# Spreading the experts' weights over the partitions with DMAs from a scratch row in memory

### Which function is being tuned?

```
x = x + xattn(layernorm(x), ctx, ctx)          # relu(q Wq), relu(k Wk), relu(v Wv), 16 heads, softmax
y = layernorm(x)
p = softmax(y @ router_w); w, idx = top_k(p, 4); w = w / sum(w)
h = gelu(y @ up_w[e]); o[e] = h @ down_w[e]    # all 8 experts, 128 -> 512 -> 128
x = x + sum over the 4 chosen experts of w * o[e]
```

### What was edited?

The transposed weights (8 experts x 512 tokens, now plain 32-bit floats that are not split in two) are stored to a scratch tensor in memory, one for odd and one for even groups; SyncE then loads for each expert its row of 512 weights into all 128 partitions of `wb`, which has two buffers. The store and the loads for experts 0 and 1 are issued at slot 4, that for expert e from 2 on at slot 4e, after the product of expert e - 2. `pick` and what builds it, the matmuls and the ScalarE copies of the spreading, and the splitting of the weights on VectorE are taken out. TensorE begins a bank of `p_y` after the product of expert e - 2. The diff, cut to its core:

```diff
         r_both = sb("r_both", [P, 2, E], F32R)
 
         ident = sb("ident", [P, P])
-        pick = sb("pick", [P, E, P], F32R)
         earlier = sb("earlier", [P, E, E])
         minus_half = sb("minus_half", [P, PAIRS])
         e_base = sb("e_base", [P, E])
...
         x1 = sb("x1", [P, 2, PAIRS, D])
         x2_hi = sb("x2_hi", [P, 2, TOK], F32R)
         x2_lo = sb("x2_lo", [P, 2, TOK], F32R)
-        wT = sb("wT", [P, TOK], F32R)
+        wT = sb("wT", [E, TOK])
+        w_dram = nc.dram_tensor("w_dram", [2, E, TOK], F32).ap()
 
         logit_max = sb("logit_max", [P, PAIRS])
         logits = sb("logits", [P, PAIRS, E])
...
         w_sum = sb("w_sum", [P, PAIRS])
         w_inv = sb("w_inv", [P, PAIRS])
         w_norm = sb("w_norm", [P, PAIRS, E])
-        w_round = sb("w_round", [P, PAIRS, E], F32R)
-        w_split = sb("w_split", [P, PAIRS, 2, E])
 
         h_full = sb("h_full", [P, NH, TOK])
 
         w_raw = h_full[:].rearrange("p a m -> p (a m)")[:, 0:3 * D].rearrange("p (i d) -> p i d", i=3)
         h_hi = sb("h_hi", [P, NH, TOK], F32R)
         h_lo = sb("h_lo", [P, NH, TOK], F32R)
-        wb = sb("wb", [P, TOK])
+        wb = sb("wb", [P, 2, TOK])
         prod = sb("prod", [P, 2, TOK])
         acc = sb("acc", [P, TOK])
 
...
                 sp.wait_ge(out_ready, g + 1)
                 sp.dma_start(o_v[g], o_sb[:]).then_inc(stored, 16)
 
+            def spread_weight(g, odd, e):
+
+                if e >= 2 or begun(g):
+                    sp.wait_ge(prod_ready, E * g + e - 1)
+                sp.dma_start(wb[:, e % 2, :], w_dram[odd, e:e + 1, :].broadcast_to([P, TOK])).then_inc(wb_loaded[e % 2], 16)
+
             def experts(g, odd, slot):
+                if slot == W_TURN + 2:
+                    sp.wait_ge(wT_ready, g + 1)
+                    sp.dma_start(w_dram[odd], wT[:]).then_inc(w_stored, 16)
+
+                    sp.wait_ge(w_stored, 16 * (g + 1))
+                    spread_weight(g, odd, 0)
+                    spread_weight(g, odd, 1)
+                if slot % CH == 0 and slot // CH >= 2:
+                    spread_weight(g, odd, slot // CH)
                 if slot == OUT + 1 and begun(g):
                     store(g - 1)
 
...
                     act.wait_ge(x2_turned, g + 1)
                     nc.scalar.copy(x2_hi[:, odd, :], p_t[:]).then_inc(x2_hi_ready, 1)
 
-            def spread_weight(g, e):
-
-                act.wait_ge(wb_made, E * g + e + 1)
-                if e or begun(g):
-
-                    act.wait_ge(prod_ready, E * g + e)
-                nc.scalar.copy(wb[:], p_y[:, (e + 1) % 2, :]).then_inc(wb_ready, 1)
-
             def experts(g, odd, slot):
-                if slot % CH == 2:
-                    if slot > CH:
-                        spread_weight(g, slot // CH - 1)
-                    elif begun(g):
-                        spread_weight(g - 1, E - 1)
                 if slot == W_TURN + 1:
 
+                    if begun(g):
+                        act.wait_ge(w_stored, 16 * g)
                     act.wait_ge(wT_turned, g + 1)
-                    nc.scalar.copy(wT[0:2 * E, :], p_m[0:2 * E, :]).then_inc(wT_ready, 1)
+                    nc.scalar.copy(wT[:], p_m[0:E, :]).then_inc(wT_ready, 1)
                 act.wait_ge(up_done, U * g + slot + 1)
                 if slot >= NH or begun(g):
 
...
                     nc.scalar.activation(h_hi[:, slot % NH, :], p_u[:, slot % 2, :], ACT.Gelu_apprx_tanh).then_inc(h_hi_act, 1)
 
             def drain(g):
-                spread_weight(g - 1, E - 1)
+                pass
 
             by_group(act, front, back, experts, drain)
 
...
                 for hp in range(2):
                     for r in range(PAIRS):
                         nc.vector.memset(v_rows[SEQ * hp:SEQ * (hp + 1), r, :, hp, DH * T:], 1.0).then_inc(v_zeroed, 1)
-                nc.vector.memset(f32(wT[:]), 0.0).then_inc(zeroed, 1)
-
-                dve.wait_ge(pool_const, 8)
-                nc.vector.tensor_copy(pick[:].rearrange("p e m -> p (e m)"), raw_pick()).then_inc(pick_ready, 1)
-                dve.wait_ge(pick_ready, 1)
-                dve.wait_ge(zeroed, 2)
-
-
+                dve.wait_ge(zeroed, 1)
...
                     nc.vector.tensor_tensor(w_norm[:], w_sel[:], w_inv[:].unsqueeze(2).broadcast_to([P, PAIRS, E]),
-                                            ALU.mult).then_inc(route_step, 1)
-                    dve.wait_ge(route_step, 6 * g + 6)
-                    nc.vector.tensor_copy(w_round[:], w_norm[:]).then_inc(round_done, 1)
-                    dve.wait_ge(round_done, g + 1)
-                    nc.vector.tensor_copy(w_split[:, :, 0, :], f32(w_round[:]))
-                    nc.vector.tensor_tensor(w_split[:, :, 1, :], w_norm[:], f32(w_round[:]), ALU.subtract).then_inc(weights_ready, 1)
+                                            ALU.mult).then_inc(weights_ready, 1)
 
             def weigh(g, e):
 
                 dve.wait_ge(down_done, U * g + CH * (e + 1))
-                dve.wait_ge(wb_ready, E * g + e + 1)
+                dve.wait_ge(wb_loaded[e % 2], 16 * (E // 2 * g + e // 2 + 1))
                 if e >= 2:
 
                     dve.wait_ge(acc_ready, (E - 1) * g + max(e - 2, 1))
                 elif begun(g):
 
                     dve.wait_ge(acc_ready, (E - 1) * g)
-                nc.vector.tensor_tensor(prod[:, e % 2, :], p_y[:, e % 2, :], wb[:], ALU.mult).then_inc(prod_ready, 1)
+                nc.vector.tensor_tensor(prod[:, e % 2, :], p_y[:, e % 2, :], wb[:, e % 2, :], ALU.mult).then_inc(prod_ready, 1)
 
             def residual(g, odd):
                 dve.wait_ge(out_turned, g + 1)
...
                 e, c = unit // CH, unit % CH
                 high_done(pe, g, unit)
                 low_done(pe, g, unit)
-                if c == 0 and (e or begun(g)):
-
-                    pe.wait_ge(wb_ready, E * g + e)
+                if c == 0 and (e >= 2 or begun(g)):
+
+                    pe.wait_ge(prod_ready, E * g + e - 1)
                 three(p_y[:, e % 2, :], dn_hi[:, e, c, :], dn_lo[:, e, c, :], h_hi[:, unit % NH, :], h_lo[:, unit % NH, :],
                       start=(c == 0), stop=(c == CH - 1)).then_inc(down_done, 1)
 
...
                 pe.wait_ge(acc_ready, (E - 1) * (g + 1))
 
                 turn(p_m, acc[:].rearrange("p (r m) -> p r m", r=PAIRS)).then_inc(out_turned, 1)
-
-            def spread_weight(g, e):
-
-                if e == 0:
-                    pe.wait_ge(wT_ready, g + 1)
-                if e or begun(g):
-
-                    pe.wait_ge(prod_ready, E * g + e)
-                nc.tensor.matmul(p_y[:, (e + 1) % 2, :], pick[:, e, :], wT[:], start=True, stop=True).then_inc(wb_made, 1)
 
             def experts(g, odd, slot):
                 first = not begun(g)
...
                     down(g, slot - LAG)
                 elif not first:
                     down(g - 1, U + slot - LAG)
-                if c == 1:
-                    if e:
-                        spread_weight(g, e - 1)
-                    elif not first:
-                        spread_weight(g - 1, E - 1)
                 if slot == W_TURN:
 
                     pe.wait_ge(weights_ready, g + 1)
                     for r in range(PAIRS):
-                        mm = nc.tensor.transpose(p_m[0:2 * E, r * P:(r + 1) * P],
-                                                 w_split[:, r, :, :].rearrange("p a e -> p (a e)"), ident[:])
+                        mm = nc.tensor.transpose(p_m[0:E, r * P:(r + 1) * P], w_norm[:, r, :], ident[:])
                     mm.then_inc(wT_turned, 1)
                 if slot == OUT and not first:
                     turn_out(g - 1)
...
             def drain(g):
                 for unit in range(U - LAG, U):
                     down(g - 1, unit)
-                    if unit == U - 2:
-                        spread_weight(g - 1, E - 1)
                 turn_out(g - 1)
 
             by_group(pe, front, back, experts, drain)
```

More of the change, by code:

```diff
@@ L192, in build @@
         w_split_done = sem("w_split_done")
-        pick_ready = sem("pick_ready")
         var_ready = [sem(f"var_ready_{k}") for k in (1, 2)]
@@ L233, in build @@
         wT_turned = sem("wT_turned")
-        round_done = sem("round_done")
         compared = sem("compared")
         wT_ready = sem("wT_ready")
-        wb_made = sem("wb_made")
-        wb_ready = sem("wb_ready")
+        w_stored = sem("w_stored")
+        wb_loaded = [sem(f"wb_loaded_{k}") for k in (0, 1)]
         up_done = sem("up_done")
@@ L258, in raw_weights @@
             return probs[:].rearrange("p r h k -> p (r h k)")
-        def raw_pick():
-            return h_full[:, 2:4, :].rearrange("p a m -> p (a m)")
         def raw_down():
@@ L418, in _ @@
         def _(pool):
-            sel = raw_pick().rearrange("p (e m) -> p e m", e=E)
             nc.gpsimd.memset(ident[:], 0.0).then_inc(pool_const, 1)
             nc.gpsimd.memset(earlier[:], 1.0).then_inc(pool_const, 1)
```

(24 more changed lines are left out.)

### What does the profiler show before the change?

One profiled execution on the slowest core, in us unless ns is written; L12 is line 12 of the kernel. 1 busy time (PEld: TensorE's weight loads), 2 busy tenths in 40 slices (PEclk: granted clock), 3 DMA queues, 4 the chain that ended last, 5 costly groups with the idle time before them and its releaser, 6 DMA issues.

```text
span 1242.4 us, 21307 instructions
## 1 busy us (share of the span) xinstructions
PE 1161.9 (94%) x5987; PEld 971.7 (78%) x5987; DVE 969.1 (78%) x1929; ACT 690.4 (56%) x1109; POOL 692.2 (56%) x550
## 2 busy tenths in 40 slices
PE   2559999999999999999999999999999999999997
PEld 2548888887888878888787887888788888888875
DVE  6647797878779688787878878787787978787776
ACT  3115556565555656556565654656565565656564
POOL 4035474746547464664746466484654747465684
PEclk9969999999999999999999999999999999999999
DMA  8360605133070432507033140613306051320000
GB/s 204 62 80 15 81 1 78 26 44 62 10 94 2 68 38 32 72 6 94 7 55 48 25 79 3 84 20 54 51 15 89 2 76 27 43 43 10 1 9 9
DMA packets 85339, 56.42 MB, mean 45 GB/s; under 512 B 22736, under 2 KB 84048, under 8 KB 85200
## 3 DMA queue, kind: packets, MB, share of 16 engines
q1 hardware_dynamic: 84816, 54.23, 29.8%
q0 software_dynamic: 384, 0.53, 0.2%
HBM read 12.78 MB, written 4.19 MB: 14 GB/s over the span
## 4 chain that ended last, share of the span: by engine, by line
PE 67%; DVE 15%; issue 8%; SPq 4%; POOL 2%; ACT 2%; DMA 2%; DVEq 0%; POOLq 0%; ACTq 0%
PE p_m L951 8%; PE p_u L843 7%; PE p_y L843 7%; PE p_s L917 7%; PE p_u L845 7%; PE p_u L844 7%; PE p_y L845 6%; PE p_y L844 6%; PE p_s L933 4%; DVE probs L718 3%; SPq L327 3%; DVE xn L639 3%; DVE h_lo L820 2%; DVE stats L626 2%; DMA q_rows<-q_lo 2%
## 5 line engine op out<-in xcount | busy, mean ns | idle before, releaser
L489 POOL TENSOR_TENSOR h_lo<-h_full,h_hi 128x512 fp32r<-128x512 f32 x256 | 342.0, 1341 | 346.6 <-DVE h_hi L817 309.8
L567 ACT ACTIVATE h_full<-p_u 128x512 f32<-128x512 f32 x512 | 306.4, 599 | 393.2 <-PE p_u L845 346.9
L820 DVE TENSOR_TENSOR h_lo<-h_full,h_hi 128x512 fp32r<-128x512 f32 x256 | 243.2, 956 | 46.7 <-ACT h_hi L572 41.9
L843 PE MATMUL p_u<-x_hi,up_hi 128*128 128x512 f32 x512 | 218.2, 426 | 9.9 <-issue 9.9
L843 PE MATMUL p_y<-h_hi,dn_hi 128*128 128x512 f32 x512 | 205.9, 402 | 10.2 <-DVE h_lo L820 9.3
L845 PE MATMUL p_u<-x_hi,up_lo 128*128 128x512 f32 x512 | 203.1, 397 | 0.0
L844 PE MATMUL p_u<-x_lo,up_hi 128*128 128x512 f32 x512 | 202.6, 396 | 0.0
L845 PE MATMUL p_y<-h_hi,dn_lo 128*128 128x512 f32 x512 | 202.2, 395 | 0.0
L844 PE MATMUL p_y<-h_lo,dn_hi 128*128 128x512 f32 x512 | 201.7, 394 | 0.0
L817 DVE CAST h_hi<-h_full 128x512 fp32r<-128x512 f32 x272 | 129.4, 480 | 26.5 <-ACT h_full L567 24.3
L917 PEld LDWEIGHTS p_s<-k_rows,q_rows 128*128 128x128 f32 x496 | 120.9, 326 | 36.3 <-issue 19.3
(11 more groups left out here) (131 smaller groups left out, 1664.7 us busy)
## 6 DMA issues: line engine op xcount, KB each, us to landing
k_rows<-k_hi SPq DMA_DIRECT2D x128, 64.0 KB
k_rows<-k_lo SPq DMA_DIRECT2D x128, 64.0 KB
q_rows<-q_hi SPq DMA_DIRECT2D x124, 64.0 KB
q_rows<-q_lo SPq DMA_DIRECT2D x124, 64.0 KB
c_in<-in_ctx_dram SPq DMA_DIRECT2D x16, 256.0 KB, 11.7
x_in<-in_x_dram SPq DMA_DIRECT2D x16, 256.0 KB, 12.0
v_rows<-v_sb SPq DMA_DIRECT2D x64, 64.0 KB, 6.7
out_dram<-c_in SPq DMA_DIRECT2D x16, 256.0 KB, 7.7
```

Source lines behind the costliest of these rows:

```text
L489: nc.gpsimd.tensor_tensor(h_lo[:, slot % NH, :], h_full[:, slot % NH, :], f32(h_hi[:, slot % NH, :]), ALU.subtract).then_inc(h_lo_pool, 1)
L567: nc.scalar.activation(h_full[:, slot % NH, :], p_u[:, slot % 2, :], ACT.Gelu_apprx_tanh).then_inc(h_full_ready, 1)
L820: nc.vector.tensor_tensor(h_lo[:, slot % NH, :], h_full[:, slot % NH, :], f32(h_hi[:, slot % NH, :]), ALU.subtract).then_inc(h_lo_dve, 1)
L843: nc.tensor.matmul(out, lhs_hi, rhs_hi, start=start, stop=False)
```

### How long did it take before?

| | before |
|---|---|
| median of runs | 1246.39 us |
| profiled execution, its span | 1242.4 us |
| PE busy | 1161.9 us, 94% |
| DVE busy | 969.1 us, 78% |
| ACT busy | 690.4 us, 56% |
| POOL busy | 692.2 us, 56% |
| DMA queue q1 | 54.23 MB, 29.8% of 16 engines' span |
| chain that ended last | PE 67%, DVE 15%, issue 8%, SPq 4% |

### Faster or slower?

Slower: a run takes 4.1% more time than it did.

The changed kernel takes 1299.01 us, the median of 4 runs (1293.96 to 1301.67), against 1246.1 us before in the same comparison; the ratio is 1.0406, with a 95% interval of 1.0365 to 1.0447. By the medians it is 53 us slower, outside the predicted range and on the other side. Its profiled execution spans 1299.5 us.

A forecast was written before the change was run, and what follows sets the result against it. The prediction took the kernel to be bound by TensorE where the change acts. It summed 1246.4 - 30 (matmuls taken out) + 7 (late loads) = 1223 us, with a range of 1212 to 1243 us.

The forecast's parts named there:

- TensorE sets the pace, so that 128 matmuls of 0.24 us are 30 us: On TensorE, gapless in middle steps: taking out 128 spreading matmuls of 0.24 us each saves about 30 us.
- The copies on ScalarE pay only by shortening a hand-over: On ScalarE, 56% busy: taking out its 128 copies pays only by shortening a hand-over; no size given.
- Expert 0's store and load fit into 11 us: Expert 0's weights have 11 us for store and load before they are needed; even a 4 us load holds.
- The tight load is that of expert 5, behind the value moves, and it costs up to 1 us: Expert 5's load, behind value moves in SyncE's queue, lands at the edge: up to 1 us wait in some 13 steps.
- 7 us lost of 30: Expert 5's waits and a tighter last step for expert 0 together lose some 7 us of the 30 gained.
- The strongest way to the other side: Expert 5's load takes 12.0 us behind the backlog; 47 us paid for 30 gained, 1263 us; chance of slower 0.15.

### Why was the prediction wrong?

The main cause of the 53 us is that the load of expert 4's weights comes too late. SyncE issues in order, and puts this load behind 16 query moves: in a middle group its buffer was free at 674.8 us, it was issued at 684.0 us, landed 15.0 us later, and VectorE stood 5.8 us before the product. 13 of 16 groups have such a wait, 64.4 us together; between the first weighted product and the last, 64.4 us lost less 10.5 us gained are the 53.9 us by which that part grew. With this load and that of expert 5, which the value moves hold up in the same way, issued by ScalarE instead, nothing else changed and all 128 loads still made, the kernel took 1240.8 us, 0.6% less than before (0.9939, 0.9906 to 0.9972), and the waits for loads shrank to 0.5 us.

- *TensorE sets the pace, so that 128 matmuls of 0.24 us are 30 us.* This step failed in size. Without store and loads (and so with products that are not weighted) the kernel took 1236.9 us against 1248.3 us, and 10.5 us less between the first product and the last. A matmul that starts as soon as the one before it has gone can still stand in a place where TensorE would wait next. The scores (the products of queries and keys) after expert 0's product start 2.80 us after it with two, one or no spreading matmul ahead of them, since they wait for VectorE; without store and loads, TensorE's waits of this kind were 9.5 us instead of 0.4. Another 4.5 us went in four groups in which the granted clock was 0.84 to 0.94 for a stretch that ran at 1.00 before, part of it at the lower of its two levels, 1.2 instead of 2.4 GHz, in the first of them 2.7 us after TensorE had stood 0.34 us for VectorE. If they add up, these two make some 14 of the 20 us that are missing; no run shows where the rest is. The forecast read the absence of gaps in a few us as the limit of all stages. The Trainium skill, "Perfetto Trace Analysis", section "Identifying the Most-Contended Engine", warns that matmul busy time is no good measure of how close TensorE is to its roofline. Here it was 94% busy, and about 35% of the time taken from it came back as a shorter kernel.
- *The copies on ScalarE pay only by shortening a hand-over.* ScalarE lost 73.5 us of work, and the chain that ended last hardly runs through it in either kernel (2% and 1%). No run took the copies out alone.
- *Expert 0's store and load fit into 11 us.* Right: in a middle group the two loads behind the store were issued from 642.75 us, landed in 3.1 us, and the product began without a wait at 652.91 us.
- *The tight load is that of expert 5, behind the value moves, and it costs up to 1 us.* This step failed most. The load of expert 4, earlier in the same queue and right behind the query moves, was not looked at. With expert 4's load alone moved ahead of the query moves the kernel took 1276.1 us, and then expert 5 waited 4.0 us in a middle group: this place was tight too, and its wait had been hidden behind the first.
- *7 us lost of 30.* Measured: about 64 us lost, 11 us gained.
- *The strongest way to the other side* had the mechanism right, a load behind a backlog with a landing of 12 us, but named expert 5 only, and counted that half of a 7 us wait would be hidden by TensorE's lead: 1263 us. Nothing was hidden: with 5.8 us of waiting, the distance from expert 3's product to expert 4's grew by 5.9 us, and the 64.4 us of waits are the whole difference to the kernel without loads. It also took the 12.0 us, the median landing of the input load, as a landing behind the moves of the values, which expert 5's load follows. That load goes out behind the query moves and ahead of the values, where expert 4's load was put, so the number was there for the load that was left out. SyncE's queue before:

```profile
651.23 1.27 SPq L327 DMA_DIRECT2D q_rows<-q_lo  x2
...
654.16 0.38 SPq L359 DMA_DIRECT2D x_in<-in_x_dram  x1
654.64 8.25 SPq L396 DMA_DIRECT2D v_rows<-v_sb  x4
```

Of the two delays of expert 4's load, the 9.2 us until it is issued is the one that the runs with ScalarE took away; the landing shrank with it, from 15.0 to 10.3 us. By an estimate from these rows, 15.0 us from 674.8 us would still have been in time for the product, due at about 693.2 us, 6.0 us after expert 3's; and 10.3 us from 684.0 us would have been 1 us late.

What is left open: why the same load lands in 6.3 us in one group, 11 us in two and 13 to 16 us in the others with query moves; why the granted clock fell in some groups; and why the loop's back edge costs more when TensorE's program grows.

### What carries over to other kernels?

Before work is moved to a transfer, write down for every one of the transfers when its buffer is free, when the issuing engine reaches it in program order, what has been issued before it, and when it is needed; the late one decides, and the median time to landing says nothing about it. If one is late, mend it and look again, since its wait gives the next one time. And take time off an engine at its face value only if what follows does not wait for another engine: look at when the next dependent instruction starts, not at whether there is a gap.

### What did the runs show that was not expected?

- With expert 4's load issued from ScalarE's queue, it took 10.3 us to land while SyncE's query moves were under way, against 3.0 and 3.3 us in the two groups without them. It was in time only because it was issued 9 us earlier.
- With each spreading matmul of the kernel before doubled, the five groups in which the program's loop returns grew by 1.3 to 4.5 us, an ordinary one by 1.0 us, from 72.1 to 73.1 us.
- The stretch ahead of the first product took between 108.9 and 119.1 us in the profiled executions, in no order that follows the edits (119.1 us without loads, 111.9 us with the matmuls doubled). This alone moves a run by several us, and is why the part from the first product to the last is given beside the medians.
